# Mask tiles of the third layer made inside the second layer's loop

### Which function is being tuned?

```python
def _L1_gnn_ref(x, adj):                      # the second layer
    mask = adj > 0
    logs = jax.vmap(lambda xi: _logmap(x, xi))(x)      # all pairs: distance, arctanh
    v = jnp.sum(jnp.where(mask[..., None], logs, 0.0), axis=1)
    return _expmap(v, x)

def _L2_gnn_ref(h, adj, W, a):                # the third layer
    Wh = h @ W
    a1, a2 = (a[:F_OUT, 0], a[F_OUT:, 0])
    e = (Wh @ a1)[:, None] + (Wh @ a2)[None, :]
    e = jax.nn.leaky_relu(e, negative_slope=ALPHA)
    scores = jnp.where(adj > 0, e, jnp.float32(NEG_INF))
    attention = jax.nn.softmax(scores, axis=1)
    return jax.nn.elu(attention @ Wh)

h = jnp.maximum(_layernorm(x, axis=-1), 0.0)
x = x + _L1_gnn_ref(h, adj)
h = jnp.maximum(_layernorm(x, axis=-1), 0.0)
x = x + _L2_gnn_ref(h, adj, L2_gnn_W, L2_gnn_a)
```

### What does the change do?

Twelve of the 16 tiles of mask - 1, tiles 4 to 15, are made inside the second layer's loop, one behind each of the pairs 4 to 15. Tiles 0 to 3 stay where they were. For this absent8 lies in the last quarter of `big`, which the second layer does not use; ScalarE's rolled loop over the pairs 4 to 15 is written out, and TensorE's wait counts tiles in the order in which they are now made.

```diff
-N8_AHEAD = 12
+EARLY = 12
...
-        assert cut[0] <= T * N
+        assert cut[0] <= T * N - EARLY * N // 4
...
-        absent8 = carve(T * N // 4).bitcast(F8).rearrange("p (j i) -> p j i", j=T)
...
-        assert cut[0] <= T * N
+        assert cut[0] <= T * N - T * N // 4
+        absent8 = big[:, T * N - T * N // 4:T * N].bitcast(F8).rearrange("p (j i) -> p j i", j=T)
...
+            def absent(j):
+
+                nc.scalar.activation(absent8[:, j, :], mask8[:, j, :], ACT.Copy, bias=-1.0, saturate=False)\
+                    .then_inc(S["absent_ready"], 1)
+
...
+            act.wait_ge(S["mask_ready"], len(HIDDEN))
...
-            with act.Fori(4, NB - NB % 4, 4) as p0:
-                for k in range(4):
-                    pair(p0 + k, k)
+            for p in range(4, NB - NB % 4):
+                pair(p, p % 4)
+                absent(T - EARLY + p - 4)
...
-            act.wait_ge(S["mask_ready"], len(HIDDEN))
-
-            def absent(j):
-                nc.scalar.activation(absent8[:, j, :], mask8[:, j, :], ACT.Copy, bias=-1.0, saturate=False)\
-                    .then_inc(S["absent_ready"], 1)
...
-            for j in range(4, 8):
-                absent(j)
...
-            absent(8)
-            absent(9)
...
-            for j in range(10, N8_AHEAD):
-                absent(j)
...
-                if j < T - N8_AHEAD:
-                    absent(N8_AHEAD + j)
...
-                pe.wait_ge(S["absent_ready"], j + 1)
+                pe.wait_ge(S["absent_ready"], EARLY + j + 1 if j < T - EARLY else T)
```

### Where does the old version spend its time?

How to read it: one execution, slowest core, us unless ns; L and a number is a source line. 1 busy time by engine, 2 the same in 40 slices (tenths; PEclk the granted TensorE clock), 3 DMA queues, 4 the chain that set the end, 5 groups by cost and what they waited for, 6 DMA issues and landing times.

```text
span 542.2 us, 5860 instructions
## 1 busy us (share of the span) xinstructions
PE 434.0 (80%) x2195; PEld 206.7 (38%) x2195; DVE 376.7 (69%) x572; ACT 274.5 (51%) x317; POOL 161.3 (30%) x106
## 2 busy tenths in 40 slices
PE   0387889999999998657889888884176399999997
PEld 0221222233333334413456655653165212221597
DVE  5868886431101016567999999998889998678575
ACT  2376675603333112357777876735777194555310
POOL 7450555500000002126898888850000000000000
PEclk9995999999999999755899999998556689999999
DMA  8994000000000000000000000000000000000001
GB/s 290 409 422 169 2 0 1 0 1 0 1 0 1 0 1 0 0 1 1 1 0 1 1 0 2 0 1 0 1 1 0 0 0 1 2 0 2 0 1 40
DMA packets 7482, 18.35 MB, mean 34 GB/s; under 512 B 5280, under 2 KB 5408, under 8 KB 5408
## 3 DMA queue, kind: packets, MB, share of 16 engines
q1 hardware_dynamic: 6480, 17.83, 8.4%
q10 hardware_dynamic: 976, 0.17, 0.2%
HBM read 17.47 MB, written 0.52 MB: 33 GB/s over the span
## 4 chain that ended last, share of the span: by engine, by line
PE 51%; DVE 38%; issue 4%; POOL 3%; ACT 3%; DMA 1%; ACTq 0%; DVEq 0%; POOLq 0%
PE ps L609 21%; DVE big L1276 7%; PE ps L698 4%; PE ps L831 4%; PE ps L709 4%; DVE big L1112 3%; DVE rowmax L1003 3%; PE ps L888 3%; DVE ps L1306 3%; PE ps L579 2%; PE ps L835 2%; DVE big L1139 2%; PE ps L822 2%; DVE big L1126 2%; DVE big L1120 2%
## 5 line engine op out<-in xcount | busy, mean ns | idle before, releaser
L609 PE MATMUL ps<-big,ht 128*64 128x512 f32 x384 | 84.3, 594 | 0.0
L698 PE MATMUL ps<-big 128*128 128x512 f32 (+3 forms) x92 | 45.0, 598 | 20.4 <-DVE big L1126 20.3
L709 PE MATMUL ps<-big,feat 128*66 128x128 f32 (+3 forms) x368 | 58.2, 314 | 0.0
L251 POOL TENSOR_TENSOR big<-big 128x1024 f32<-128x1024 f32 x16 | 43.6, 2728 | 34.7 <-ACT big L374 34.6
L1022 DVE TENSOR_TENSOR ht<-ps,st 128x512 f32<-128x512 f32 x6 | 4.2, 692 | 69.6 <-PE ps L622 69.6
L466 ACT ACTIVATE big<-ps,st 128x1024 f32<-128x1024 f32 x32 | 35.6, 1114 | 29.2 <-PE ps L822 29.2
L709 PEld LDWEIGHTS ps<-big,feat 128*66 128x66 f32 x368 | 43.4, 138 | 18.0 <-issue 14.4
L535 PE MATMUL ps<-idf,feat 128*64 128x128 f32 (+1 forms) x64 | 12.4, 352 | 45.2 <-DVE feat L970 21.7
L1306 DVE SCALAR_TENSOR_TENSOR ps<-big,st 128x1024 f32<-128x1024 f32 x32 | 41.3, 1292 | 7.8 <-ACT big L466 7.0
L609 PEld LDWEIGHTS ps<-big,ht 128*64 128x64 f32 x384 | 26.9, 137 | 51.3 <-issue 51.3
L1003 DVE TENSOR_REDUCE rowmax<-ps 128x1 f32<-128x1024 f32 x32 | 38.1, 1221 | 10.1 <-PE ps L569 9.8
(11 more groups left out here) (237 smaller groups left out, 795.8 us busy)
## 6 DMA issues: line engine op xcount, KB each, us to landing
big<-in_adj_t SPq DMA_DIRECT2D x16, 1024.0 KB, 21.7
xs<-in_x SPq DMA_DIRECT2D x1, 512.0 KB, 4.5
out<-xs SPq DMA_DIRECT2D x4, 128.0 KB, 2.0
idf<-in_ident ACTq DMA_DIRECT2D x1, 64.0 KB, 3.0
w_sb<-in_w ACTq DMA_DIRECT2D x1, 32.0 KB, 11.1
bias_sb<-in_bias ACTq DMA_DIRECT2D x1, 32.0 KB, 13.5
sel_sb<-in_sel ACTq DMA_DIRECT2D x1, 2.0 KB, 4.1
wkq<-in_w_k ACTq DMA_DIRECT2D x1, 2.0 KB, 3.7
```

Of the source, the lines that this page charges most:

```text
L251: nc.gpsimd.tensor_tensor(two("dist", b), two("dist", b), two("inv_s", b), ALU.mult)\
L609: last = nc.tensor.matmul(ps[h * D:(h + 1) * D, 6 + n % 2, :], src, attn[:, j, c * CH:(c + 1) * CH], start=(j == 0), stop=(j == T - 1))
L698: last = nc.tensor.matmul(ps[:, c % 2, s * P:(s + k) * P], xa[:, j * P:(j + 1) * P], xt[:, i * P:(i + k) * P], start=True, stop=True)
L709: return nc.tensor.matmul(ps[0:AUG, bank, (i % TC) * P:(i % TC + k) * P], src, w, start=first, stop=True, skip_group_check=True)
```

### How fast was the old version?

| | us |
|---|---|
| median of three runs | 547.2 |
| the profiled execution | 543.98 |
| its span | 542.2 |
| busy: TensorE / VectorE / ScalarE / GpSimd | 434.0 / 376.7 / 274.5 / 161.3 |

### What was predicted before the run?

VectorE was taken to set the loop's pace; twelve pairs lengthened over the Relu cost about 12 us, less 0.5 to 1 us behind the loop: +11 on 547.2, predicted 558 us, 8 times in 10 between 551 and 566.

### Faster or slower?

The kernel now needs 2.6% more time.

The kernel with the change takes 560.2 us (median of four runs, 559.03 to 561.19) against 546.6 us before: a ratio of 1.026 (95% interval 1.023 to 1.030), slower by 13.6 us.

A forecast was written before the change was run, and what follows sets the result against it.

The forecast's parts named there:

- The slack on the way to the Relu: Second layer's loop: the next pair's Relu has 0.9 us of slack; a 1.9 us tile makes VectorE's product 1.0 us late.
- nothing gives the delay back: Each loop pair: the next logarithm waits for VectorE's second product, 3.7 us behind the first, so the 1.0 us stays.
- The gain behind the loop: Behind the loop: twelve tiles, 22.8 us of ScalarE's work, go away, nearly none waited for; 0.5 to 1 us back.
- predicted sum of +11 us: Whole kernel: about 12 us lost over twelve pairs, less 0.5 to 1 us gained behind the loop, on 547.2 us.
- strongest way to the other side: Loop: VectorE's order has slack in pairs waiting for GpSimd, hiding the tiles; the later stage gives back 2 us: 545 us.
- way to more: Loop: PE is less busy in longer pairs, and a granted clock falling from 1.00 would lengthen them further; no size given.

### Why was the prediction right?

**The main cause.** The prediction said that the tiles would lengthen the loop by way of the Relu, and that is what happened. The change made the kernel 13.6 us slower (560.2 against 546.6 us) because each of the twelve mask tiles, 1.89 us of ScalarE's time, stood between the exponential of a pair and the Relu of the next pair, for which VectorE, the engine that sets the loop's pace, waits. VectorE's wait for the Relus rose from 0.4 to 9.8 us over the loop, and the loop from its first to its last logarithm grew by 12.6 us, 1.05 us for each tile. With the same twelve tiles in the same loop, but made between the pair's second Relu and the logarithm behind it, where ScalarE had waited about 1.7 us for VectorE, the kernel took 545.1 us against 546.2 us before: the same as without the change. With the twelve tiles left out it took 547.9 us, the same within the interval too. So neither the amount of work nor the written-out loop nor the new place in memory has a part in it.

**The slack on the way to the Relu: the right path, and a size that held in the mean.** The prediction read a slack of 0.9 us from the timeline of one pair, put the tile of 1.9 us against it and got 1.0 us of delay for each of twelve pairs. Measured are 1.05 us in the mean, but 0.49 to 1.53 us in the single pair. Before the change the Relu ended 0.04 to 1.37 us ahead of VectorE's product, 0.77 in the mean, and with whole tiles the product came 4.59 or 4.60 us behind the logarithm in all twelve. A tile moved the Relu by 1.80 us and not by 1.9, as each instruction starts some 0.1 us before the one ahead of it ends (the tile at 290.84 us, the exponential's end at 290.94). A slack taken 0.1 us too long and a tile taken 0.1 us too long cancel: that is luck. The Trainium skill, "ScalarE: Activation LUTs", section "What ACT_TABLE_LOAD costs", gives 186 ns + 0.833 ns for each column for an activation with immediate scale and bias, which makes an estimate of 1.89 us at 2048 columns and 1.04 us at 1024; the trace agrees, with 1.89 and 1.04 us on these fp8 tiles.

**That nothing gives the delay back: right.** VectorE's own work fills the other half of the cycle, from its first product to the next logarithm (3.77 us before and 3.75 after, in the mean of twelve pairs), so ScalarE's idle time at the logarithm couldn't take the tile in. ScalarE waited there 14.2 us in all even after the change. Idle time before a wait takes in work that stands directly ahead of that wait; for the work behind the wait it comes too early.

**The gain behind the loop: mis-sized.** The prediction gave 0.5 to 1 us back for the tiles that go away there. It is 0.0. From the copy of the layer's last sums to the first exponent of the third layer were 58.75 us before and 58.77 us after, and the rest of the kernel was as long as before, though ScalarE had 12 x 1.9 = 22.8 us less to do there. In the 24 us in which the last four tiles had stood, VectorE is busy 23.64 us (23.65 before).

**The tail of the loop: missed.** The prediction counted twelve pairs and nothing behind them. From the last logarithm to the copy of the sums the kernel took 23.23 us instead of 21.73. About 0.4 us are the way over GpSimd, which was late by the last tile: the copy of the first half of the layer's sums came 8.51 us behind the last logarithm instead of 8.08. The other 1.1 us go with a lower clock of TensorE, see below. Together these tell why the predicted sum of +11 us fell short: the loop cost 12.6 us where it had 12, the tail 1.5 where it had nothing, and the gain was nothing where it had up to 1, which makes 14.1 us.

**The second path: missed, and hidden.** A tile behind the exponential also delays the two older logarithms, and GpSimd's subtraction in every second pair waits for those and VectorE's weights for the subtraction. Slack there, read in one pair: 0.2 us ahead of GpSimd (the logarithm ended at 274.83 us, the subtraction began at 275.00) and 0.25 us behind it. With whole tiles VectorE's wait for GpSimd rose from 0.8 to 2.8 us, but the Relu ended later still in eleven of twelve pairs, and in the twelfth the two paths were equally long, so the sum came out without this one. With half tiles of 1.04 us at the change's place, nearly free by a slack of 0.9 us, the kernel took 553.3 us against 546.2 and the loop grew by 4.2 us: by the chain of waits 2.3 us of it over GpSimd and 1.7 us over the Relu, most of that in two pairs in which the Relu had had 0.04 us of slack. The same halves cost the loop 4.3 us ahead of the older logarithms with the first Relu spared, but 0.5 us behind them. The prediction's strongest way to the other side was that VectorE has slack in the pairs that wait for GpSimd, so that the loop hides the tiles. In those pairs the Relu's slack was 0.04 to 1.37 us, never the 1.80 us that a tile takes.

**The clock in the loop: no loss.** The prediction's way to more was a falling clock of TensorE in the longer pairs. TensorE is less busy in the longer pairs (13.52 of 16.79 us), but the granted clock was 1.00 in the two pairs just told of, and from the fourth to the last logarithm its mean is 0.97 in both kernels.

### What carries over to other kernels?

An engine with idle time has room first of all where it waits: put added work directly in front of that wait, as here, where the same twelve tiles that cost 14 us elsewhere cost nothing. The price of work at any other place is its length less the slack to each reader of what comes behind it on that engine, and the reader with the least slack sets it; look at all of them, also two pairs on, and in every kind of iteration: one pair showed 0.9 us of slack where the twelve had 0.04 to 1.37. Work taken away from an engine that nobody waits for gives no time back: here it was 22.8 us of it.

### What did the runs show of the hardware?

In the tail of the loop TensorE's granted clock fell in the profiled execution of the change, though the code there is the same. Windows of both kernels from the copy of the first half of the sums on, before and then after (span, us, then busy us and instructions of TensorE, its weight loads, VectorE, ScalarE and GpSimd; the clock is the third number from the end):

```profile
357.57:364.00 6.43, 4.41 (x29) 3.28 (x30) 6.39 (x9) 0.99 (x2) 3.28 (x3) 1.00 0.00 0
```

```profile
372.38:379.00 6.62, 4.73 (x20) 3.48 (x21) 6.59 (x10) 1.00 (x2) 3.27 (x3) 0.74 0.01 2
```

The same 22 matrix products there, before and then after:

```profile
360.33 3.42 PE L709 MATMUL ps<-big,feat 128*66 128x384 f32 x22
```

```profile
375.46 4.69 PE L701 MATMUL ps<-big,feat 128*66 128x384 f32 x22
```

The mean clock of the window is 0.74, with 0.50, the level of 1.2 GHz, from 375.40 to 377.00 us and 1.00 again from 379 us on. The products took 1.3 us longer, and the stretch up to the second copy 14.72 instead of 13.65 us. Just ahead of it TensorE had waited 1.92 us for VectorE in both kernels, and before that it had worked through pairs with more idle time in them than before the change. With the tiles ahead of the logarithm, with the tiles left out, or with half tiles at any place, the clock stayed at 1.00 in the tail. That the longer pairs are what brings it down was not tried by itself.

VectorE's multiplication for the weights, 128x1024 out of two SBUF operands, takes 1.22 or 1.23 us where GpSimd is idle when it starts (in the kernel before at 286.12 us, say), and 1.28 to 2.92 us in the loop where it starts within one of GpSimd's multiplications with the mask (2.57 us in the kernel before at 277.61, where such a one had begun at 277.31). The Trainium skill, "SBUF — State Buffer", section "Who interferes with whom", says that a VectorE instruction with two SBUF inputs contends with a GpSimd instruction that reads SBUF; the trace agrees. The six of them that start so within the loop took 13.2 us in all before the change and 14.6 after. So in this loop a later subtraction on GpSimd, with its multiplication right behind it, costs VectorE more than its wait.
